# Moving a batch's plain token products into the batch ahead of it

### What is the reference?

```python
def cond(x, weight, bias, lora_a, lora_b, scaling, adapter_id):
    base = jnp.einsum('bsi,oi->bso', x, weight) + bias
    low = jnp.einsum('bsi,bri->bsr', x, lora_a[adapter_id])
    delta = jnp.einsum('bsr,bor->bso', low, lora_b[adapter_id])
    return base + scaling[adapter_id][:, None, None] * delta

def ffn(x, gate_w, base_w, base_b, lora_A, lora_B):          # E, K, R = 8, 2, 16
    weights, selected = jax.lax.top_k(jnp.einsum('bsd,ed->bse', x, gate_w), 2)
    weights = jax.nn.softmax(weights, axis=2)
    w_full = jnp.sum(jax.nn.one_hot(selected, 8) * weights[..., None], axis=2)
    low = jnp.einsum('bsd,erd->ebsr', x, lora_A)
    lora_out = jnp.einsum('ebsr,eor,bse->bso', low, lora_B, w_full)
    return jnp.einsum('bsd,od->bso', x, base_w) + base_b + 2.0 * lora_out

out = x + ffn(cond(x, ...), ...)
```

### Which lines change?

The plain products of batch b + 1 (`first_blocks`) are issued in batch b between P7 and P5. The transposes of its token stack stand inside P3 of batch b, and the stack products of both tiles inside P1 of its own batch. The high and low parts and copies of the token stack move along on ScalarE and VectorE. The last three 112-column expert products come ahead of P5 instead of behind it, and the copy of their result ahead of a left sum. On VectorE the low part of the first tile's weighted expert ranks comes ahead of three low parts of x.

```diff
--- before.py
+++ after.py
@@ -621,11 +621,12 @@
                 if b:
                     act.wait_ge(s_prod, NP * b)
                     left_sum_high(b, S4)
-                    token_stack_high(t)
-                copy_stack(t)
-                token_stack_high(t + 1)
-                exp_gap(t)
-                copy_stack(t + 1)
+                    exp_gap(t)
+                else:
+                    copy_stack(0)
+                    token_stack_high(1)
+                    exp_gap(0)
+                    copy_stack(1)
                 act.wait_ge(s_prod, NP * b + P1 + 1)
                 if b:
                     act.wait_ge(s_st21, 16 * b)
@@ -650,9 +651,15 @@
                     left_sum_high(b + 1, S2)
                     act.wait_ge(s_prod, NP * b + P7 + 1)
                     left_sum_high(b + 1, S3)
+                copy_first_out(b, 1)
+                if b < B - 1:
+                    token_stack_high(t + TPB)
                     act.wait_ge(s_prod, NP * b + P5 + 1)
                     left_sum_high(b + 1, S1)
-                copy_first_out(b, 1)
+                    act.wait_ge(s_cfree, b + 1)
+                    copy_stack(t + TPB)
+                    token_stack_high(t + TPB + 1)
+                    copy_stack(t + TPB + 1)
 
 
         @block.vector
@@ -868,8 +875,8 @@
                 if b:
                     write_c12(b - 1)
                     left_sum_low(b, S4)
-                    token_stack_low(t)
-                token_stack_low(t + 1)
+                else:
+                    token_stack_low(1)
                 routing(t)
                 routing(t + 1)
                 dve.wait_ge(s_p1, b + 1)
@@ -877,11 +884,11 @@
                 if b:
                     dve.wait_ge(s_st12, 16 * b)
                 dve.tensor_tensor(c12, ps[B_BANK][:, 0:HALF], c21, ALU.add).then_inc(s_u2, 1)
+                weighted_low(t)
                 if b < B - 1:
                     x_low(b + 1, 0, A11)
                     x_low(b + 1, 1, A21)
                     x_low(b + 1, 2, A12)
-                weighted_low(t)
                 if b < B - 1:
                     x_low(b + 1, 3, A22)
                 weighted_low(t + 1)
@@ -892,6 +899,8 @@
                 dve.wait_ge(s_u3, b + 1)
                 dve.wait_ge(s_x21, b + 1)
                 dve.tensor_tensor(c21, ps[D_BANK][:, 0:HALF], c22, ALU.add).then_inc(s_c21, 1)
+                if b < B - 1:
+                    token_stack_low(t + TPB)
                 dve.wait_ge(s_c21, b + 1)
                 dve.wait_ge(s_prod, NP * b + P5 + 1)
                 dve.tensor_tensor(c22, ps[C_BANK][:, 0:HALF], c22, ALU.add).then_inc(s_q5, 1)
@@ -899,6 +908,7 @@
                 dve.wait_ge(s_x22, b + 1)
                 dve.tensor_tensor(c22, ps[B_BANK][:, 0:HALF], c22, ALU.add).then_inc(s_c22, 1)
                 if b < B - 1:
+                    token_stack_low(t + TPB + 1)
                     left_sum_low(b + 1, S2)
                     left_sum_low(b + 1, S3)
                     left_sum_low(b + 1, S1)
@@ -1032,17 +1042,30 @@
             half_cols = {1: BLOCKS[1], 2: BLOCKS[2]}
             pe.wait_ge(s_blo, NB)
             pe.wait_ge(s_free, NB * (MT - 1))
-            for b in range(B):
+
+            def first_blocks(b, between=()):
+
                 t = TPB * b
                 pe.wait_ge(s_xlo, 4 * b + 4)
                 pe.wait_ge(s_as, b + 1)
                 if b:
+                    pe.wait_ge(s_co, 2 * b - 1)
+                first_block(t)
+                if b:
                     pe.wait_ge(s_co, 2 * b)
-                first_block(t)
-                first_block(t + 1, between=[(2, lambda: transpose_stack(t)), (5, lambda: first_stack_product(t))])
+                first_block(t + 1, between)
+
+            first_blocks(0, between=[(2, lambda: transpose_stack(0)), (5, lambda: first_stack_product(0))])
+            for b in range(B):
+                t = TPB * b
+                last = b == B - 1
                 if b:
                     pe.wait_ge(s_c11, b)
-                product(b, P1, A_BANK, True, between=[(1, lambda: transpose_stack(t + 1)), (3, lambda: first_stack_product(t + 1))])
+                if b == 0:
+                    first_steps = [(1, lambda: transpose_stack(1)), (3, lambda: first_stack_product(1))]
+                else:
+                    first_steps = [(1, lambda: first_stack_product(t)), (3, lambda: first_stack_product(t + 1))]
+                product(b, P1, A_BANK, True, between=first_steps)
                 if b:
                     pe.wait_ge(s_c22, b)
                 product(b, P6, B_BANK, True)
@@ -1060,16 +1083,19 @@
                 product(b, P7, B_BANK, False, between=[(1, lambda: transpose_weighted(t + 1))])
                 pe.wait_ge(s_lwl, t + 2)
                 expert_products(1, n1, ps[D_BANK][:, 0:HALF]).then_inc(s_x21, 1)
+                expert_products(1, first_cols, conv_out(1)).then_inc(s_cx, 1)
+                if not last:
+                    first_blocks(b + 1)
                 if b:
                     pe.wait_ge(s_c12, b)
                 product(b, P5, C_BANK, True)
-                expert_products(1, first_cols, conv_out(1)).then_inc(s_cx, 1)
                 pe.wait_ge(s_u3, b + 1)
                 stack_product(1, B_BANK, *half_cols[2], start=True)
                 expert_products(1, n2, ps[B_BANK][:, 0:HALF]).then_inc(s_x22, 1)
                 pe.wait_ge(s_q5, b + 1)
                 stack_product(0, C_BANK, *half_cols[2]).then_inc(s_cfree, 1)
-                product(b, P3, C_BANK, False)
+                product(b, P3, C_BANK, False, between=[] if last else [(0, lambda: transpose_stack(t + TPB)),
+                                                                       (3, lambda: transpose_stack(t + TPB + 1))])
                 expert_products(0, n2, ps[C_BANK][:, 0:HALF]).then_inc(s_x12, 1)
 
 
```

### What did one profiled run look like?

The page is one execution under the profiler, slowest core; times in us unless marked ns, Lnnn a source line. Parts: engine busy times, 40 slices in busy tenths (PEclk is TensorE's granted clock), DMA queues, the critical chain, the costliest instruction groups (busy, mean ns, idle before and its releaser), DMA issues.

```text
span 353.9 us, 5197 instructions
## 1 busy us (share of the span) xinstructions
PE 345.8 (98%) x1944; PEld 317.4 (90%) x1944; DVE 212.5 (60%) x544; ACT 101.5 (29%) x231; POOL 94.5 (27%) x101
## 2 busy tenths in 40 slices
PE   8999999999999997999999999999999999999996
PEld 6799998999999996899999999899999999999995
DVE  3897887976954297356545564653743833834722
ACT  5554103142233232213223221331331341331110
POOL 3001564723408470500410230140050050050000
PEclk9999999999999999899999999999999999999999
DMA  7861288264160695052042024034026007003002
GB/s 240 255 223 60 72 263 340 101 272 172 59 213 8 217 418 225 33 146 85 33 120 112 34 86 145 3 116 146 2 77 188 0 35 228 1 35 112 2 33 87
DMA packets 18141, 44.21 MB, mean 125 GB/s; under 512 B 2115, under 2 KB 9411, under 8 KB 17860
## 3 DMA queue, kind: packets, MB, share of 16 engines
q1 hardware_dynamic: 17972, 43.76, 35.7%
q10 hardware_dynamic: 144, 0.13, 0.2%
HBM read 27.54 MB, written 16.64 MB: 125 GB/s over the span
## 4 chain that ended last, share of the span: by engine, by line
PE 73%; DVE 9%; DMA 7%; SPq 6%; issue 2%; ACT 1%; POOL 1%; DVEq 0%; POOLq 0%; ACTq 0%
PE ps L1018 37%; PE ps L939 14%; PE ps L971 12%; PE ps L999 7%; DMA x_raw<-xT 3%; DVE wf_hl L244 2%; PE ps L983 2%; DVE bsum L677 2%; DMA t_dram<-stg 2%; DVE wc_hl L244 2%; SPq L323 2%; DMA p_dram<-p_hl 2%; DMA bsum<-base_b 1%; SPq L321 1%; SPq L278 1%
## 5 line engine op out<-in xcount | busy, mean ns | idle before, releaser
L939 PE MATMUL ps<-wf_hl,wc_hl 128*128 128x456 f32 (+1 forms) x504 | 89.6, 339 | 0.3 <-DVE wc_hl L244 0.3
L939 PEld LDWEIGHTS ps<-wf_hl,wc_hl 128*128 128x128 f32 x504 | 82.6, 188 | 7.0 <-DVE wc_hl L244 0.7
L971 PE MATMUL ps<-g,x 128*128 128x264 f32 x384 | 49.7, 285 | 0.0
L971 PEld LDWEIGHTS ps<-g,x 128*128 128x128 f32 x384 | 48.6, 188 | 0.3
L1018 PE MATMUL ps<-back,s 128*128 128x456 f32 x192 | 45.6, 373 | 0.0
L1018 PEld LDWEIGHTS ps<-back,s 128*128 128x128 f32 x192 | 35.8, 190 | 3.6
L677 DVE SCALAR_TENSOR_TENSOR bsum<-wf_hl,bc,bsum 128x456 f32<-128x456 f32 (+1 forms) x48 | 35.6, 788 | 1.6 <-DMA bsum<-base_b 1.0
L999 PE MATMUL ps<-wc_hl,lw_hl 128*128 128x456 f32 (+1 forms) x144 | 31.4, 336 | 2.5 <-DVE lw_hl L244 2.5
L1018 PE MATMUL ps<-back,x 128*128 128x456 f32 x144 | 33.8, 370 | 0.0
L241 ACT ACTIVATE s<-x_raw 128x512 fp32r<-128x512 f32 x32 | 19.4, 629 | 42.9 <-PE ps L1018 25.5
L455 POOL TENSOR_TENSOR x_raw<-x_raw 128x512 f32<-128x512 f32 x8 | 10.3, 1287 | 77.2 <-DVE x L244 77.2
(11 more groups left out here) (100 smaller groups left out, 456.7 us busy)
## 6 DMA issues: line engine op xcount, KB each, us to landing
x_raw<-xT SPq DMA_DIRECT2D x8, 1024.0 KB, 5.4
back<-t_dram SPq DMA_DIRECT2D x7, 912.0 KB, 8.5
t_dram<-stg SPq DMA_DIRECT2D x2, 2280.0 KB, 9.6
out<-o_sb SPq DMA_DIRECT2D x16, 284.0 KB, 2.1
out<-o_sb SPq DMA_DIRECT2D x16, 228.0 KB, 2.4
wc_raw<-wc SPq DMA_DIRECT2D x6, 512.0 KB, 4.3
wf_raw<-wf SPq DMA_DIRECT2D x5, 580.0 KB, 4.7
t_dram<-stg SPq DMA_DIRECT2D x2, 912.0 KB, 6.8
```

The costliest lines, as they stand in the source:

```text
L939: ins = pe.matmul(block_sums(q, b), wc_hl[q % 2][:, a, k * P:(k + 1) * P], wf_moving[b][:, m, k, :], start=(k == 0 and n == 0), stop=(k == ...
L971: ins = pe.matmul(ps[CONV_BANK[h]][:, 0:CW], x[:, 2 * h + i % 2, a, i // 2, :], g[:, m, i, :], start=(i == 0 and n == 0), stop=False, skip ...
```

### How long did it take before?

| | |
|---|---|
| time, median of 3 runs | 354.77 us (354.29 to 355.39) |
| profiled execution, its own time | 355.68 us |
| its span | 353.9 us, mean granted TensorE clock 0.995 |
| TensorE matmul busy | 345.8 us, 98% of the span |
| VectorE busy | 212.5 us, 60% |
| ScalarE busy | 101.5 us, 29% |
| GpSimd busy | 94.5 us, 27% |
| chain of waits, TensorE's share | 73% |
| granted clock from 144 to 146 us | 0.50 |
| granted clock from 146 to 148 us | 0.66 |

### Did it help?

The kernel needs nearly the same time, 0.44% more.

The changed kernel takes 356.15 us (median of 20 executions, 354.89 to 357.41); the kernel before, beside it, 354.75 us (20 executions, 352.72 to 356.45). The ratio is 1.0044, 95% interval 1.0026 to 1.0063: slower by 1.6 us, of which the interval leaves 0.9 to 2.2 us. The two medians lie 1.4 us apart.

The account below looks back on a forecast made before the run. The prediction took TensorE to bound the kernel where the change acts. Its terms were 354.8 - 0.6 (shorter wait in batch 0) + 0.8 (new wait behind P5) = 355.0 us, range 352.9 to 356.9 us.

Parts of the forecast that it names:

- TensorE bounds the batches: In the fifth batch TensorE was busy 28.00 of 28 us; moving 48 plain products (6 us) adds or drops no product.
- Batch 0 gains 0.6 us: Ahead of batch 0's first expert products, TensorE's 2.49 us wait ends about 0.6 us sooner; 1.9 us remain.
- The clock still falls behind the shorter wait: In batch 0, the clock was expected to fall behind the remaining 1.9 us wait; if spared, about 353 us.
- A new wait appears behind P5: At the stack product into P5's bank, TensorE waits for VectorE's read: about 0.1 us in each of 8 batches, +0.8 us.
- strongest way to slower: Behind P5 a whole weight load is exposed, 0.25 us a batch; the tight copy adds 0.1 us in seven: 356.9 us.
- slower by over 0.3%: Forecast outcome for the whole kernel's time: slower by over 0.3%, chance 0.23.
- no difference: Forecast outcome for the whole kernel: 355.0 us, no difference to be measured; within 0.3%, chance 0.57.
- The output copy that the second token tile of the next batch needs: The second output copy, needed by the next token tile, was claimed to have about 0.2 us of slack.
- The routing starts 1.1 us later: Against a batch's first product, the routing starts about 1.1 us later, with 0.7 us to spare.

### Why was the prediction right in its mechanism and off in one size?

**The main cause of the slowdown** is a stop of TensorE in each batch that the change brings in by moving three small products. The three 112-column expert products used to stand behind P5 and filled 0.28 us while VectorE read P5's bank. The next product that writes this bank, the stack product, loaded its weights only 0.07 us behind the end of that read: there was as good as no slack. With the small products ahead of P5, the weight load has to wait 0.35 us for VectorE in each of the eight batches, and P3 starts 0.23 us later against the products ahead of it. A batch takes 28.19 us instead of 27.93. With only these three products moved and nothing else of the change, the kernel took 355.92 us (ratio to the kernel before 1.0035, interval 1.0011 to 1.0059) and a batch 28.12 us. With the whole change but P5 issued ahead of the plain products, which gives VectorE 6 us for its read, it took 354.30 us (0.9981, 0.9955 to 1.0008) and a batch 27.91 us. Two ends stay open: about 0.07 us a batch of the slowdown, and 0.8 us by which the whole (+1.6 us) exceeds that and its two parts taken alone (the small products +1.2 us, VectorE's new order -0.9 us), which the intervals leave room for.

The clock is not the cause. Among executions with a mean granted clock of 0.999 or 1.00 the mean span was 353.7 us for the changed kernel (7 executions) and 351.7 us for the kernel before (7); among those with 0.993 to 0.995 it was 354.8 us (13) and 353.2 us (19). Those of the kernel before are from 29 executions taken beside the later runs.

- *TensorE bounds the batches, and moving its products neither adds nor removes work.* Right as far as tested. With the plain products a batch early, but behind P5, and the stop gone, a batch took 27.91 us against 27.93.
- *Batch 0 gains 0.6 us, since VectorE makes the low part of the weighted ranks ahead of three low parts of x.* Right in its mechanism, and the size is loosely known: the wait went from 2.49 to 2.03 us. With this order alone, in the kernel before, the wait was 1.76 us and the kernel took 353.84 us (0.9973, 0.9947 to 0.9999).
- *The clock still falls behind the shorter wait.* So it did in the profiled execution: P7 with its transpose took 4.15 us (141.65 to 145.80), and 4.16 us before, against 2.60 us in a batch at full clock. That both profiled executions had the fall is luck: it came in some executions of each kernel and not in others, as the last section shows.
- *A new wait appears behind P5, about 0.1 us in each of eight batches, +0.8 us in all.* This is the step that missed, in its size. It measured 0.23 us at that place, about 1.8 us over eight batches. The estimate took the small products' 0.28 us off the start of the stack product's matmul, which gave 263.15, just when VectorE ended. What the wait holds is the weight load, and that starts 0.21 us ahead of its matmul (263.22 and 263.43 before). The load would have come at 263.22 - 0.28 = 262.94, 0.21 us too early; with the hand-over of 0.06 us from VectorE's end to the load that makes 0.27 us. In the changed kernel the load was held for 0.34 us (from 183.90, when it could have followed the load ahead of it, to 184.24), as the experts' products also follow the first stack product 0.06 us sooner there (0.21 us behind its start in place of 0.27). Of this 0.1 us is won back behind it, since P3 starts 0.31 us behind the held load (184.24 to 184.55) and 0.41 us behind the free one (263.22 to 263.63). The prediction's strongest way to slower had this size, 0.25 us a batch, with 0.7 us for a tight copy on top that did not come; slower by over 0.3% had a chance of 0.23 there, and no difference 0.57.
- *The output copy that the second token tile of the next batch needs has only 0.2 us to spare.* It held: the 48 plain products run in one piece of 6.04 us, with no gap between the tiles. The 0.1 us in each of seven batches that the strongest way to slower put on this copy did not appear.
- *The routing starts 1.1 us later against a batch's first product, with 0.7 us to spare.* Right: 1.04 us later in the fifth batch (1.56 behind P1 instead of 0.52), and VectorE still sat idle 0.99 us before the weighted ranks came.

With the measured sizes of these two waits the sum would have been 354.8 - 0.5 + 1.8 = 356.1 us, where 356.15 were measured. So close an agreement is partly luck, as a batch grew by 0.26 us and not by 0.23. The range of 352.9 to 356.9 us held the time, but the forecast of no difference did not hold: the ratio is 1.0044 and its interval, 1.0026 to 1.0063, lies above 1.

The Trainium skill bears on this step: its page "TensorE: Matmul & The Clock Gate", section "Step-by-step: what each phase is for", says that weight loads are pulled ahead of matmuls in flight, if the row groups don't conflict or the load goes to the background weight buffer, while the matmuls keep their order. The trace agrees where nothing is waited for: the load comes 0.21 us ahead of its matmul (263.22 and 263.43), while the matmul ahead of it still runs (until 263.59). Behind the wait the load is held as well: it could have come at 183.90 and came at 184.24 us.

### What carries over to other kernels?

On an engine that never seems idle, a small product may be the filler that covers another engine's read of a PSUM bank; before moving it, find the next instruction that waits for that read and take its slack from the start of its weight load, not of its matmul. A busy share of 100% does not show such stops: compare the length of one period and the gaps between weight loads, and read the waits of the weight loads and not those of the matmuls alone. And a change of several parts is best priced part by part: here the reordering on VectorE gained (353.84 us alone), the move of three small products cost (355.92 us alone), and with the large products issued a batch early, behind P5, a batch was no longer than before (27.91 against 27.93 us).

### What did the runs show of the hardware?

The fall of the clock in batch 0 does not follow the length of the wait ahead of it. In the profiled executions it came behind waits of 2.49 us (kernel before) and 2.03 us (changed kernel), and stayed away behind 2.63 us (the three small products moved alone), 1.94 us (P5 ahead of the plain products) and 1.76 us (VectorE's order alone), as the windows view of the run with the 2.63 us wait shows. Columns: busy us and count for matmuls, weight loads, VectorE, ScalarE, GpSimd, then granted clock, DMA share and GB/s; the wait lies in the first two rows.

```profile
138.00:140.00 2.00, 0.98 (x5) 0.56 (x3) 0.54 (x1) 1.20 (x3) 0.00 (x0) 1.00 0.01 2
140.00:142.00 2.00, 0.39 (x4) 0.39 (x4) 2.00 (x5) 1.15 (x3) 0.00 (x0) 1.00 0.00 0
142.00:144.00 2.00, 2.00 (x13) 1.77 (x12) 0.15 (x1) 0.82 (x2) 1.69 (x2) 1.00 0.00 0
144.00:146.00 2.00, 2.00 (x13) 1.84 (x11) 0.82 (x2) 0.28 (x1) 1.92 (x2) 1.00 0.37 145
```

Of the changed kernel's 20 executions, 13 had a mean granted clock of 0.994 or 0.995 and a mean span of 354.8 us, and 7 had 1.00 and 353.7 us. So a part of the spread between executions of one kernel goes with the mean clock, about 1 us here and 1.5 us in the kernel before (353.2 us at 0.993 to 0.995, 351.7 us at 1.00). Of the kernel before 7 of 29 executions kept 0.999 or more, of the changed one 7 of 20, and 3 or 4 of 12 in each of the three other kernels; no effect of the shorter wait can be told from these counts. What decides it was not tried.

The part of the kernel that the change does not touch varies as well: the first P1 began between 127.52 and 128.71 us in the five traces. A difference of 0.4% could be told by the spans of single executions only after both this and the clock were taken out; the length of a batch, the same within 0.04 us from batch to batch in any one of these traces except the changed kernel's (28.15 to 28.22), showed it at once.
